# Second layer's attention: maxima turned before they are split, and the query made by one fp32 product

**Trace summary.** The page is one execution under the profiler, slowest core; times in us unless marked ns, Lnnn a source line. Parts: engine busy times, 40 slices in busy tenths (PEclk is TensorE's granted clock), DMA queues, the critical chain, the costliest instruction groups (busy, mean ns, idle before and its releaser), DMA issues. The chain is left out here.

```text
span 3140.2 us, 62476 instructions
## 1 busy us (share of the span) xinstructions
PE 2713.0 (86%) x15886; PEld 1854.2 (59%) x15886; DVE 1995.6 (64%) x4785; ACT 1433.0 (46%) x2253; POOL 1111.7 (35%) x1622
## 2 busy tenths in 40 slices
PE   4649999999999779999555999999999997999985
PEld 3425445455455479999442555555555555999974
DVE  3688888888888323222575877777777773333327
ACT  1316666666666422222441555555555554444431
POOL 1031111111111245530113666666666663554100
PEclk9969999999999889999556999999999998999995
DMA  6944444444444467652864776767767764777439
GB/s 222 275 74 70 68 72 71 73 71 73 71 74 69 138 217 212 210 158 71 234 206 99 164 166 159 171 158 166 165 156 168 168 156 117 228 230 225 134 92 278
DMA packets 517052, 465.57 MB, mean 148 GB/s; under 512 B 118416, under 2 KB 376304, under 8 KB 514672
## 3 DMA queue, kind: packets, MB, share of 16 engines
q1 hardware_dynamic: 471120, 396.42, 53.8%
q0 software_dynamic: 20000, 55.68, 4.9%
q10 hardware_dynamic: 25856, 12.59, 1.4%
HBM read 221.14 MB, written 115.41 MB: 107 GB/s over the span
## 5 line engine op out<-in xcount | busy, mean ns | idle before, releaser
L1539 DVE TENSOR_REDUCE d_maxima<-d_ps_m 128x1 f32<-128x512 f32 x1024 | 676.2, 688 | 106.7 <-PE d_ps_m L1612 96.6
L1504 ACT ACTIVATE d_probs<-d_ps_s 128x1024 f32<-128x1024 f32 x512 | 503.7, 1022 | 369.0 <-PE d_ps_s L1593 369.0
L2171 ACT ACTIVATE d_probs<-d_ps_s 128x512 f32<-128x512 f32 (+1 forms) x704 | 381.3, 561 | 307.6 <-PE d_ps_s L2371 304.2
L1612 PE MATMUL d_ps_m<-d_k,d_q 96*128 96x512 f32 x1024 | 397.6, 432 | 19.7 <-DVE d_ps_o L1520 19.2
L1018 PEld LDWEIGHTS c_ps_y<-c_down,c_hT 128*128 128x128 f32 x3328 | 405.5, 192 | 11.0
L1018 PE MATMUL c_ps_y<-c_down,c_hT 128*128 128x128 f32 x3328 | 406.0, 275 | 0.0
L1007 PE MATMUL c_ps_h<-c_xT,c_up 128*128 128x256 f32 x1664 | 400.4, 384 | 0.0
L2252 DVE CUSTOM_DVE_ANT_0 d_masked<-d_ps_m,mask 128x384 f32<-128x384 f32 (+1 forms) x512 | 302.8, 621 | 145.1 <-PE d_ps_m L2396 142.5
L1042 POOL DMA_INDIRECT routed<-c_y,c_tags x288 | 275.8, 958 | 291.1 <-DVE c_y L1117 216.2
L1472 POOL DMA_INDIRECT slots_in<-d_rows,d_index x128 | 124.0, 969 | 691.1 <-DMA d_rows<-xn 632.1
L1612 PEld LDWEIGHTS d_ps_m<-d_k,d_q 96*128 96x128 f32 x1024 | 196.0, 192 | 275.7 <-DVE d_maxima L1539 220.9
(11 more groups left out here) (292 smaller groups left out, 3529.3 us busy)
## 6 DMA issues: line engine op xcount, KB each, us to landing
d_qk<-d_parts SPq DMA_DIRECT2D x768, 128.0 KB
c_down<-in_down SPq DMA_DIRECT2D x152, 256.0 KB
d_x<-d_x_parts SPq DMA_DIRECT2D x192, 128.0 KB, 2.4
c_up<-in_up SPq DMA_DIRECT2D x76, 258.0 KB
c_up<-in_up SPq DMA_DIRECT2D x76, 256.0 KB
c_rows<-slots_in SPq DMA_DIRECT2D x144, 132.0 KB, 2.6
d_q<-q SPq DMA_DIRECT2D x128, 128.0 KB
d_rows<-xn SPq DMA_DIRECT2D x256, 64.0 KB, 2.3
```

The costliest lines, as they stand in the source:

```text
L1504: act.activation(probs[:, offset % PROBS, 2 * pair:2 * pair + 2, 0:wide], pair_scores(kb, pair), ACT.Exp, scale=L.scale).then_inc(exps, 1)
L1539: dve.tensor_reduce(maxima[:, h, qb:qb + 1], ps_m[r][:, :], AX.X, ALU.max).then_inc(drained, 1)
L1612: mm = pe.matmul(bank[:, 0:wide], q[g][0:M_ROW, h, qb * P:(qb + 1) * P], k[g][0:M_ROW, h, 0:wide], start=True, stop=True)
L2171: act.activation(probs[kb][:, i * heads:(i + 1) * heads, :], ps_s[r][:, 0:heads * wide].rearrange("p (h n) -> p h n", h=heads), ACT.Exp, s ...
```

**Timings so far.**

| | before |
|---|---|
| median of 3 runs | 3142.45 us (3140.11 to 3146.4) |
| profiled execution, its own time | 3142.19 us |
| its span in the profile | 3140.2 us |
| TensorE busy | 2713.0 us (86%) |
| VectorE busy | 1995.6 us (64%) |
| ScalarE busy | 1433.0 us (46%) |
| GpSimd busy | 1111.7 us (35%) |
| mean granted TensorE clock | 0.925 |

**Task.**

```python
q_lat = q @ q2l_w.T + q2l_b
k_lat = k @ kv2l_w.T + kv2l_b
v_lat = v @ kv2l_w.T + kv2l_b
q_lat = q_lat * cos + _rotate_half(q_lat) * sin
k_lat = k_lat * cos + _rotate_half(k_lat) * sin
q_for_k = q_lat @ wqk_w.T + wqk_b
att = einsum('bhql,bhkl->bhqk', q_for_k, k_lat) * L ** (-0.5)
att = softmax(where(causal, att, -inf), axis=-1)
y_lat = einsum('bhqk,bhkl->bhql', att, v_lat)
```

**Modification.** The maxima of a unit are transposed as they are; the split in two parts is made of the transposed maxima, out of the bank, and two transfers send the parts. The maxima have two buffers now. For the query, a second projection of the same x with turned weights (wrq) gives the turned latent in a bank of its own; VectorE multiplies it by the sine, GpSimd adds the two mixed latents, and one fp32 product follows in place of two.

```diff
-        fold(P, P, [(t["rot"], w["wqk"])],
-             lambda eng, p: [eng.tensor_scalar(w["wqkr"][:, :], p, -1.0, None, ALU.mult)])
+        fold(P, GROUPS, [(t["rot"], w["baq"])], copy_to(w["bbq"][:, :]))
...
-        maxima = sb(f"d{l}_maxima", [P, GH, TPB])
-        m_parts = sb(f"d{l}_m_parts", [P, 2, GH, TPB])
-        mT = sb(f"d{l}_mT", [2 * GH * TPB, 2, P])
+        maxima = sb(f"d{l}_maxima", [P, 2, GH, TPB])
+        mT = sb(f"d{l}_mT", [GH * TPB, 2, 2, P])
...
-        ORDER = [((7, "q8"), (LEAD, 0), (5, "z"), (1, "turn")),
+        ORDER = [((7, "q8"), (LEAD, 0), (5, "z"), (5, "zr"), (1, "turn")),
...
                         sp.wait_ge(drained, item(b, offset - 1, "turn")[0] + 1)
-                        dst = q[mg][M_ROW:M_ROW + 2, :, :].bitcast(F32)
-                        sp.dma_start(dst.rearrange("part h (t n) -> part (h t) n", n=P), mT[:, mg % 2, :]
-                                     ).then_inc(m_in[mg], 16)
+                        for part in range(2):
+                            dst = q[mg][M_ROW + part:M_ROW + part + 1, :, :].bitcast(F32)
+                            sp.dma_start(dst.rearrange("part h (t n) -> part (h t) n", n=P), mT[:, mg % 2, part, :]
+                                         ).then_inc(m_in[mg], 16)
...
+                    zu = unit_at(b, offset, 5)[2]
+                    if kb == 1 and inside(zu, UNITS):
+                        pool.wait_ge(drained, item(b, offset - 1, "zr")[0] + 1)
+                        pool.tensor_tensor(z_mixed[:, 0, :], z_mixed[:, 0, :], z_mixed[:, 1, :], ALU.add
+                                           ).then_inc(z_summed, 1)
...
-                    if qb == 0:
-                        wait(dve, m_split, mu)
                     bank = drain(b, offset, i)
...
-                    bank = drain(b, offset, "z")
-                    for i, angle in enumerate(("cos", "sin")):
-                        ins = dve.scalar_tensor_tensor(z_mixed[:, i, :], bank[:, :], w["baq"][:, g:g + 1],
-                                                       w[angle][:, :], ALU.add, ALU.mult)
-                    ins.then_inc(drained, 1)
+                    bank = drain(b, offset, j)
+                    i, bias, angle = (0, "baq", "cos") if j == "z" else (1, "bbq", "sin")
+                    dve.scalar_tensor_tensor(z_mixed[:, i, :], bank[:, :], w[bias][:, g:g + 1], w[angle][:, :],
+                                             ALU.add, ALU.mult).then_inc(drained, 1)
...
-                def split(b, offset):
-
-                    _, _, qb, m, mu = at(b, offset + LEAD)
-                    if not inside(m, STEPS):
-                        return
-                    dve.wait_ge(drained, item(b, offset, GH - 1)[0] + 1)
-                    dve.tensor_copy(m_parts[:, 0].bitcast(F32R), maxima[:, :, :]).then_inc(m_hi, 1)
-                    dve.wait_ge(m_hi, mu + 1)
-                    dve.tensor_tensor(m_parts[:, 1].bitcast(F32R), maxima[:, :, :], m_parts[:, 0],
-                                      ALU.subtract).then_inc(m_split, 1)
...
-                        dve.wait_ge(m_in[og], 16 * (ob + 1))
-                    dve.tensor_copy(mT[:, g % 2, :], bank[0:2 * GH * TPB, 0:P]).then_inc(drained, 1)
+                        dve.wait_ge(m_in[og], 32 * (ob + 1))
+                    made = bank[0:GH * TPB, 0:P]
+                    dve.tensor_copy(mT[:, g % 2, 0, :].bitcast(F32R), made).then_inc(m_hi, 1)
+                    dve.wait_ge(m_hi, u + 1)
+                    dve.tensor_tensor(mT[:, g % 2, 1, :].bitcast(F32R), made, mT[:, g % 2, 0, :], ALU.subtract
+                                      ).then_inc(drained, 1)
...
-                    weights, i = {"z": ("wzq", 0), "ka": ("wzk", 1), "kb": ("wzr", 1)}[j]
+                    weights, i = {"z": ("wzq", 0), "zr": ("wrq", 0), "ka": ("wzk", 1), "kb": ("wrk", 1)}[j]
...
-                    pe.wait_ge(drained, item(b, offset - 3, "z")[0] + 1)
+                    pe.wait_ge(z_summed, u + 1)
                     number, r = s_item(b, offset, "q")
                     wait(pe, exps, number - S_BANKS + 1)
-                    pe.matmul(ps_s[r][:, :], w["wqk"][:, :], z_mixed[:, 0, :], start=True, stop=False)
-                    pe.matmul(ps_s[r][:, :], w["wqkr"][:, :], z_mixed[:, 1, :], start=False, stop=True
-                              ).then_inc(s_mm, 1)
+                    pe.matmul(ps_s[r][:, :], w["wqk"][:, :], z_mixed[:, 0, :], start=True, stop=True).then_inc(s_mm, 1)
...
-                    pe.wait_ge(m_split, u + 1)
-                    pe.transpose(next_bank(b, offset, "turn")[0:2 * GH * TPB, 0:P],
-                                 m_parts[:, :, :, :].rearrange("p a h t -> p (a h t)"),
+                    pe.wait_ge(drained, item(b, offset - 1, GH - 1)[0] + 1)
+                    pe.transpose(next_bank(b, offset, "turn")[0:GH * TPB, 0:P],
+                                 maxima[:, g % 2].rearrange("p h t -> p (h t)"),
                                  w["ident"][:, :]).then_inc(filled, 1)
...
                         project(b, offset, "z")
+                        project(b, offset, "zr")
                         turn_m(b, offset)
```

More of the change, by code:

```diff
@@ L249, in latent_weights @@
             dve.wait_ge(split, 4)
[L250 to L253, removed]
+            for s in "qk":
+                turned = w["wr" + s][:, :].rearrange("p (j two) -> p j two", two=2)
+                plain = w["wz" + s][:, :].rearrange("p (j two) -> p j two", two=2)
+                dve.tensor_scalar(turned[:, :, 0], plain[:, :, 1], -1.0, None, ALU.mult)
+                dve.tensor_copy(turned[:, :, 1], plain[:, :, 0])
         with nc.Block() as block:
@@ L1907, in attend_latent @@
         out_out = S("out_out")
-        filled, drained, m_hi, m_split = S("filled"), S("drained"), S("m_hi"), S("m_split")
+        filled, drained, m_hi = S("filled"), S("drained"), S("m_hi")
         x_hi, x_lo, x_in = S("x_hi"), S("x_lo"), [S(f"x_in{g}") for g in range(GROUPS)]
-        summed, q_hi, q_lo, k_hi, k_lo = S("summed"), S("q_hi"), S("q_lo"), S("k_hi"), S("k_lo")
+        z_summed, summed, q_hi, q_lo, k_hi, k_lo = S("z_summed"), S("summed"), S("q_hi"), S("q_lo"), S("k_hi"), S("k_lo")
         s_mm, exps, pv, o_copied, o_inv = S("s_mm"), S("exps"), S("pv"), S("o_copied"), S("o_inv")
@@ L2237, in largest @@
                 def largest(b, offset, i):
-                    _, _, qb, m, mu = at(b, offset + LEAD)
+                    _, mg, qb, m, mu = at(b, offset + LEAD)
                     if not inside(m, STEPS) or i >= m_items(qb):
                         return
-                    if qb == 0:
-                        wait(dve, m_split, mu)
                     bank = drain(b, offset, i)
@@ L2246, in largest @@
                         heads = GH // m_items(qb)
-                        dve.tensor_reduce(maxima[:, i * heads:(i + 1) * heads, qb],
+                        dve.tensor_reduce(maxima[:, mg % 2, i * heads:(i + 1) * heads, qb],
                                           bank[:, :].rearrange("p (h n) -> p h n", h=GH)[:, 0:heads, :] if qb == 0 else
@@ L2254, in largest @@
                         w["mask"][:, SEQ - width(qb):SEQ], 1.0, MASKED,
-                        ALU.add, ALU.max, maxima[:, i, qb:qb + 1]).then_inc(drained, 1)
+                        ALU.add, ALU.max, maxima[:, mg % 2, i, qb:qb + 1]).then_inc(drained, 1)
                 def mix_k(b, offset, j):
@@ L2267, in mix_k, with mix_z @@
                                              ALU.add, ALU.mult).then_inc(drained, 1)
-                def mix_z(b, offset):
+                def mix_z(b, offset, j):
                     _, g, u = unit_at(b, offset, 5)
@@ L2331, in step @@
                     if kb == 0:
-                        mix_z(b, offset)
+                        mix_z(b, offset, "z")
+                        mix_z(b, offset, "zr")
                         leave_m(b, offset)
@@ L2343, in step @@
                         leave_out(b, offset)
-                    if kb == 3:
-                        split(b, offset)
                 all_steps(dve, step)
@@ L2364, in scores @@
                     if kb == 0 and i == 0:
-                        pe.wait_ge(m_in[g], 16 * (nb + 1))
+                        pe.wait_ge(m_in[g], 32 * (nb + 1))
                     number, r = s_item(b, offset, i)
@@ L2447, in turn_m @@
                 def turn_m(b, offset):
-                    u = unit_at(b, offset, 1)[2]
+                    _, g, u = unit_at(b, offset, 1)
                     if not inside(u, UNITS):
                         return
-                    pe.wait_ge(m_split, u + 1)
-                    pe.transpose(next_bank(b, offset, "turn")[0:2 * GH * TPB, 0:P],
-                                 m_parts[:, :, :, :].rearrange("p a h t -> p (a h t)"),
+                    pe.wait_ge(drained, item(b, offset - 1, GH - 1)[0] + 1)
+                    pe.transpose(next_bank(b, offset, "turn")[0:GH * TPB, 0:P],
```

(7 more changed lines are left out.)

**Estimate beforehand.** It took TensorE's order of work as the bound: 0.6 us (query) plus most of 0.77 us (maxima), up to 1.4 us a unit, taken as 1.05; over about 61 units 64 us, giving 3078 us, range 3054 to 3110.

**Effect.** The edit hardly moved the run time (+0.49%).

The change took 3158.06 us (median of 8 runs, 3150.86 to 3169.23) against 3145.58 us before (8 runs). The ratio is 1.0049, 95% interval 1.0032 to 1.0066: the kernel became about half a per cent slower. The prediction was 3078 us, faster.

The account below looks back on a forecast made before the run.

Parts of the forecast that it names:

- TensorE's order of work sets the period: Second layer's attention: TensorE, busy 92% of about 14.7 us a unit, sets the pace, so work taken from it should count.
- TensorE's own gain: Attention units: less query work and idle time on TensorE, together up to 1.4 us a unit; 1.05 us taken.
- Some microseconds of slack; about half of it goes: Maxima's transfers behind SyncE's twelve placements (7.69 us): GpSimd's 1.28 us sum and a second transfer use half their slack.
- The gain on the maxima: TensorE's transpose no longer waits on VectorE's split: most of 0.77 us idle a unit should go.
- The gain on the query: TensorE drops the second fp32 product (1.02 us a unit) and adds a 405 ns projection: gains 0.6 us a unit.
- The way to the other side: Maxima land late, TensorE waits 1.6 us a unit at first scores; minus 1.4 gain, 3155 us; slower: 0.04.

Follow-up runs that it names:

- maxima's half alone: Kernel before plus only transposing maxima first, splitting them out of the bank and sending two transfers; query still by two fp32 products: 3098.45 us, ratio 0.9871.
- query's half alone: Kernel before plus only the third projection, GpSimd's sum and one fp32 product; maxima still split before the transpose, one transfer: 3214.43 us, ratio 1.0235.

**Why the prediction was wrong.**

The main cause: SyncE's queue, which issues every load and placement of this stage in order, set the pace of the attention before the change and after it, and the change made a unit in that queue longer, not shorter. A unit (four heads of one sequence) took 14.58 us before: 13.20 us of issuing, small gaps and short waits, and 1.38 us in which SyncE waited for GpSimd's differences, the low parts of queries and keys that the placements carry away. After the change it took 14.68 us: 13.77 us, since the maxima go in two transfers, and 0.91 us of waiting. What TensorE was spared turned into idle time of TensorE: 85.1 us in front of the first maxima product of a unit, in 39 of 64 units, until V had landed, against 9.0 us in 4 units before.

Taking one link out at a time shows it. The change with only the second transfer of the maxima issued by ScalarE in place of SyncE took 3106.98 us, 0.9879 of before. With only the sum moved from GpSimd to VectorE it took 3115.93 us, 0.9912 of before. With only V counted on a semaphore of its own, so that the maxima do not wait for it, it took 3099.13 us, 0.9877 of before. Each of the three alone turns the loss of half a per cent into a gain of about one. All three together took 3058.96 us, 0.9731 of before. For the kernel before itself, that the queue set the pace rests on this accounting and on the runs made from it: with the maxima's half alone the queue had one transfer more and no wait for GpSimd, and a unit took 13.74 us. No transfer was taken out of the kernel before.

Point by point:

- "TensorE's order of work sets the period" was the step that failed. It rested on TensorE's 92% of busy time. That busy time is not a fixed amount of work: it was 13.5 us a unit before (0.926 of 14.58), and 12.7 us (0.950 of 13.37) with the maxima's half, V on its own semaphore and the second transfer on ScalarE, which leaves the projections and both fp32 products as they were; the granted clock was 0.97 in the first and 1.00 in the second. Two kernels of different work on TensorE, the whole change and its maxima's half, both with V on its own semaphore, the first with the sum on VectorE, took the same 13.73 us a unit, at granted clocks of 0.97 and 1.00: SyncE issues the same twenty transfers in both. So the lower clock after the change (0.94) did not set the pace either.
- The size of TensorE's own gain came out near the 1.05 us a unit that was taken. Idle time of 0.77 us a unit in front of the transpose went, and the busy time fell by 0.3 us a unit, where 0.6 was forecast for the query. The new wait for V took it back: between 2000 and 2400 us 33.2 us in 17 units, 1.2 us a unit.
- "Some microseconds of slack; about half of it goes", on GpSimd's sum and the transfers in SyncE's queue, was judged from one block of twelve placements (7.69 us) and one transfer (0.68 us). The whole queue was not added up. In the trace of before its waits for GpSimd were 61.4 us of 650, and the transfers of a unit took 11.9 us to issue; what is left of a unit, 1.3 us, are the gaps between transfers and short waits for VectorE and TensorE (12.3 us of 650). The list of that queue's waits would have shown it before the change was run.
- The gain on the maxima was real. The transpose lost its wait (20.7 us of idle time in 400 us before, none after), and the maxima's half alone took 3098.45 us, 0.9871 of before, a gain of 42 us. SyncE's waits for GpSimd's differences went to zero in this run. The likely reason is that VectorE's long casts of the maxima in one unit of four (up to 2853 ns) had held up the scores, hence GpSimd's selection, hence those differences; that chain is read from the order of the kernel, and no run tried it by itself.
- The gain on the query was not real where it was put. The query's half alone took 3214.43 us, 1.0235 of before, although it spares TensorE a product: its sum delays GpSimd's differences, SyncE's wait grows to 2.43 us a unit, and the split of the maxima falls on GpSimd's sums and takes 1778 ns for its cast. With SyncE's queue eased in both (V on its own semaphore, second transfer on ScalarE), the kernel with the query's half and the sum on VectorE took 3058.96 us and the one without 3073.51 us: 14.5 us for 64 units, 0.23 us a unit, where 0.6 was predicted. By the same accounting (13.02 us of 13.07 without waits for GpSimd) that kernel stands on SyncE's queue again, which no run tested; what the query's half is worth with room in that queue stays open.
- The way to the other side that the prediction named, with 4% for slower, was nearly what happened: GpSimd's sum and the second transfer make TensorE wait, 1.6 us a unit, less a gain of 1.4, 3155 us. Measured were 1.2 us a unit, against a gain of some 1.0 to 1.1, and 3158.06 us. The place was another: not the first scores, behind the maxima's transfers, but the first maxima, behind V, which SyncE issues after those transfers. That the two totals lie so close is in part luck, since both terms were smaller. The error was in the chance, from a slack that was not measured.

What stays open: the steady state explains 0.10 us a unit, some 6 us of the 12.5 us between the medians. From the first load of V to the last the profiled run took 10.2 us longer (1706.0 to 2621.7 against 1701.0 to 2606.5 us), and the first load came 5.0 us later; what the filling and draining of the pipeline add to the loss was not tried by itself. These are single executions, and the eight of the change spread from 3150.86 to 3169.23 us.

**What to carry to other kernels.**

Before an engine's busy share is taken for the limit, add up the queue that issues the transfers: the time of its issues a turn, and its list of waits. If the two fill the turn, work that is spared elsewhere counts only as far as it shortens those waits, and one transfer more costs its whole issue time in every turn. A wait on one semaphore for several loads also ties a consumer to the last of them: here the maxima waited for V, which they do not use.

**What the runs showed of the hardware.**

- The time that SyncE takes to issue a transfer hardly goes with its size. In the change, between 1850 and 2500 us, the maxima's two of 8 KB took 558 to 597 ns each and V's 72 KB 612 to 632 ns; twelve placements of 128 KB took 7.69 us, 0.64 us each with the gaps, and a store of 256 KB 0.43 us. One transfer more or less in the queue moved the time of a unit without the waits for GpSimd by 0.5 to 0.7 us. The Trainium skill, page "Perfetto Trace Analysis", section "What "DMA-bound" means", counts a kernel as DMA-bound also when the issuing sequencer's track is solid with transfers; the trace of the change with V on its own semaphore and the sum on VectorE agrees (12.29 us of issuing in 13.84 us). The Trainium skill, page "DMA: Bandwidth & Descriptors", section "Issuing engines are not separate DMA queues", says that starting transfers from several engines saves only the sequencer's issue time, usually small beside the transfer; here moving one transfer to another engine was worth 1.7 points of the kernel.
- A VectorE cast of 16 columns from SBUF took 174 ns at best and 2853 ns at worst in the kernel before, and up to 4277 ns in the query's half alone. In the kernel before one such cast began while a GpSimd sum ran, and ended within 0.03 us of the two GpSimd differences that followed that sum:

```profile
2103.21 1.29 POOL L2129 TENSOR_TENSOR d_k_sum<-d_k_mixed 128x512 f32<-128x512 f32 x1
...
2104.12 2.85 DVE L2295 CAST d_m_parts<-d_maxima 128x16 fp32r<-128x16 f32 x1
...
2104.47 2.47 POOL L2143 TENSOR_TENSOR d_x_parts<-d_x_made,d_x_parts 128x512 fp32r<-128x512 f32 x2
```

  Read from the PSUM bank, as the change does it, the cast (16 partitions of 128 columns) took 268 to 280 ns in all 64 units. The Trainium skill, page "SBUF — State Buffer", section "SBUF: two separate sides", says that VectorE, in some of its instructions, and GpSimd share a pair of ports that one instruction holds to its end while the other waits. The trace agrees in that the cast ended with GpSimd's work; it shows besides that the cast did not get in between three GpSimd instructions in a row.
- The granted clock of TensorE, from 2000 to 2200 us: 0.97 before, where TensorE waited 9.4 us for the split of the maxima, up to 2.7 us at a time; 0.94 after the change, where it waited 16.7 us for V, also up to 2.7 us at a time; 1.00 (the upper level, 2.4 GHz) with all three edits, where no wait of its products was longer than 0.7 us. The busy share alone does not order these: the change with the second transfer on ScalarE was granted 0.97 at 181.65 us busy of 200, the kernel before 0.97 at 185.11 us.
